# Graph attention with residual layer norm: transposed inputs, rows of four batches together, unrolled program, 32-bit adjacency

### What does this kernel compute?

```
x: (16, 512, 128) f32     adj: (16, 512, 512) f32 of 0 and 1     8 heads, D = 128
feat_proj = (x @ fc_w + fc_b), split into heads
logits    = q_i + k_j          q = feat_proj @ q_w + q_b,  k = feat_proj @ k_w + k_b
attn      = softmax(leaky_relu(logits + (1 - adj) * -1e9, 0.01))
out       = sigmoid(concat(attn @ feat_proj) @ fp_w + fp_b + x)
result    = layernorm(x + out)
```

### What does the change do?

The kernel is rewritten around other layouts. The host hands over x both ways, the transposed adjacency, fc_w transposed by head and some small constant matrices, so the transposes of x, of fc_w and of the adjacency leave the chip's program. The adjacency stays in 32-bit floats, in three buffers, loaded by the sync queue without a cast. The rows of logits of four batches lie in one 128-partition tile: maximum, exponential, clamp, the store to DRAM and the transposes into columns are done once for four batches (batch 0 has a copy of its own at the start). The loops are unrolled. Two PSUM banks hold projections instead of three, one is for the rows alone. On VectorE the inversion of a head's sums comes last in its place, behind the added mean and the statistics; on ScalarE a head is scaled in its own place instead of the next one's.

```diff
+            def load_adj(b):
+                sp.dma_start(adj[b % 3][:], adj_v[b]).then_inc(s_adj[b % 3], 16)
...
-            def transpose_adj(b, chunks=range(NC)):
-                q = b[0]
-                for ic in chunks:
-                    sp.dma_start_transpose(adjT[q][:, :, ic * P:(ic + 1) * P],
-                                           adj_in[q][:, ic, :]).then_inc(s_adjt[q], 16)
...
+            for b in range(BATCHES):
+                group = b // GROUP + 1
+                if b == 0:
+                    sp.wait_ge(s_min, 2)
+                    sp.dma_start(rows_dram[0], rows[:]).then_inc(s_rst, 16)
+                if b < LAST:
+                    sp.wait_ge(s_rst, 16 * (2 + (b + 1) // GROUP))
+                    if b > 0:
+                        sp.wait_ge(s_w, H * NC * b)
+                    for part in range(2):
+                        spread(b + 1, part)
+                if b + 2 < BATCHES:
+                    load_adj(b + 2)
...
+                    if not (b == LAST and h == H - 1):
+                        scale_head(b, h)
...
+            def rows_of(group):
+                pe.wait_ge(s_exp, group + 1)
+                pe.wait_ge(s_xT[group % 2], 16 * (group // 2 + 1))
+                for n in range(GROUP):
+                    m = pe.matmul(ps_rows[LANE * n:LANE * (n + 1), :], w_rows[:], xT_sb[group % 2][:, n, :],
+                                  start=True, stop=True)
+                m.then_inc(s_rows_ps, 1)
...
-                    t = pe.transpose(ps_misc[:, c * P:(c + 1) * P], x_in[q][:, c, :], ident[:])
-                t.then_inc(s_xt_ps, 1)
...
+            def columns(group):
+                pe.wait_ge(s_min, group + 2)
+                pe.wait_ge(s_cols, group + 1)
                 for c in range(NC):
-                    t = pe.transpose(ps_misc[:, c * P:(c + 1) * P], row_exp[:, c * P:(c + 1) * P], ident[:])
-                t.then_inc(s_bs_ps, 1)
+                    t = pe.transpose(ps_misc[:, P * c:P * (c + 1)], rows[:, c * P:(c + 1) * P], ident)
+                t.then_inc(s_cols_ps, 1)
...
+            rows_of(0)
+            for b in range(BATCHES):
+                group = b // GROUP + 1
+                for h in range(H):
+                    head(b, h)
+                    if b == 0:
+                        if h == 0:
+                            bias(0)
+                        if h == 2:
+                            columns(0)
+                        if h == 4:
+                            mean(0)
+                    if b % GROUP == 1 and group < GROUPS:
+                        if h == 0:
+                            rows_of(group)
+                        if h == 2:
+                            bias(group)
+                        if h == 6:
+                            columns(group)
+                    if b % GROUP == 2 and group < GROUPS and h == 2:
+                        mean(group)
+                    if b < LAST and 3 <= h <= 6:
+                        proj(b + 1, 2 * (h - 3))
+                        proj(b + 1, 2 * (h - 3) + 1)
...
+                                             scalar=t_cols[:, jc, h:h + 1], in1=adj[b % 3][:, jc, :], op0=ALU.max,
+                                             op1=ALU.mult).then_inc(s_w, 1)
```

More of the change, by code:

```diff
@@ L32, with graph_attention_resnorm @@
 from concourse import mybir
-def graph_attention_resnorm(nc, x, adj, fc_w, fc_b, q_w, q_b, k_w, k_b, fp_w, fp_b, out):
+H = 8
+LANE = 32
+K_ROW, B_ROW = H, 2 * H
+SLOPE = 0.01
+LOG_LIFT = 60 * math.log(2.0)
+def graph_attention_resnorm(nc, x, xT, adjT, fcT, fp, small, mats, out):
     F32 = mybir.dt.float32
-    BF16 = mybir.dt.bfloat16
     ALU = mybir.AluOpType
@@ L71, in sem @@
             return ctx.enter_context(nc.semaphore(name))
[L74 to L98, removed]
+        fcT_sb = sb("fcT", [P, H, D])
+        fp_sb = sb("fp", [P, H, D])
+        small_sb = sb("small", [P, P + 10])
+        mats_sb = sb("mats", [P, 3, P])
+        fcb_cols = small_sb[:, 0:P]
+        qk_w = small_sb[:, P:P + 2]
+        qk_b = small_sb[:, P + 2:P + 4]
+        row_scale = small_sb[:, P + 4:P + 5]
+        row_shift0 = small_sb[:, P + 5:P + 6]
+        minus_half = small_sb[:, P + 6:P + 10]
+        ident, pick_max, fpb = (mats_sb[:, n, :] for n in range(3))
+        w_rows = sb("w_rows", [P, LANE])
+        c_parts = sb("c_parts", [P, 4])
+        c_sum = sb("c_sum", [P, 1])
+        row_shift = sb("row_shift", [P, 1])
         V = sb("V", [P, H, D])
@@ L146, in graph_attention_resnorm @@
[L146 to L157, removed]
+        s_fc = [sem(f"fc_w_loaded{n}") for n in range(2)]
@@ new lines, in graph_attention_resnorm @@
+        s_fp = [sem(f"fp_w_loaded{n}") for n in range(2)]
+        s_small = sem("small_constants_loaded")
+        s_mats = sem("matrices_loaded")
+        s_xT0 = sem("first_xT_loaded")
+        s_xT = [sem(f"xT_group_loaded{n}") for n in range(2)]
+        s_x = [sem(f"x_loaded{n}") for n in range(3)]
+        s_adj = [sem(f"adj_loaded{n}") for n in range(3)]
+        s_rst = sem("rows_stored")
+        s_C = [[sem(f"C_broadcast{n}_{part}") for part in range(2)] for n in range(2)]
+        s_out = [sem(f"out_stored{n}") for n in range(2)]
@@ L165, in graph_attention_resnorm @@
[L165 to L171, removed]
+        s_const = sem("out_const_ready")
         s_rows_ps = sem("rows_in_psum")
-        s_kmax = sem("k_max_steps")
+        s_rmax = sem("row_max_ready")
+        s_bias_ps = sem("row_bias_in_psum")
@@ L174, in graph_attention_resnorm @@
         s_bias = sem("row_bias_ready")
[L175 to L183, removed]
+        s_exp = sem("rows_exp_ready")
+        s_min = sem("rows_clamped")
+        s_cols_ps = sem("cols_in_psum")
@@ L213, in graph_attention_resnorm, with acc_steps, scaled, cols_count @@
         x_v = x.rearrange("b (c p) d -> b p c d", p=P)
-        adj_v = adj.rearrange("b (c p) n -> b p c n", p=P)
+        xT_v = xT.rearrange("b c n -> c b n")
+        adj_v = adjT.rearrange("b (c p) n -> b p c n", p=P)
         out_v = out.rearrange("b (c p) d -> b p c d", p=P)
[L221 to L250, removed]
+        STEPS = H + 1
+        def acc_steps(b, h):
+            return STEPS * b + h + 1 + (h > MEAN_AFTER)
+        def scaled(b):
+            c, at = (first_cols, 0) if b == 0 else (cols[(b // GROUP) % 2], LANE * (b % GROUP))
+            return c[:, :, at + K_ROW:at + K_ROW + H], c[:, :, at + B_ROW:at + B_ROW + H]
+        def cols_count(b):
+            return 1 if b == 0 else 2 + b // GROUP
+        def head_out(h, cs):
+            v = ps_head[h % 2][:, :, 0:2 * COLS].rearrange("p a (c m) -> p a c m", m=COLS)
+            return v[:, :, :, cs]
         block = ctx.enter_context(nc.Block())
@@ L255, in _, with spread @@
         def _(sp):
+            def spread(b, part):
+                heads = slice(0, FIRST) if part == 0 else slice(FIRST, H)
+                src = first_dram if b == 0 else rows_dram[(b // GROUP) % 2][LANE * (b % GROUP):LANE * (b % GROUP) + H, :]
+                flat = src[heads, :].unsqueeze(0).rearrange("a h n -> a (h n)")
+                sp.dma_start(C_bc[b % 2][:, heads, :].rearrange("p h n -> p (h n)"),
+                             flat.broadcast_to([P, (heads.stop - heads.start) * N])).then_inc(s_C[b % 2][part], 16)
@@ new lines, in _ @@
+            sp.dma_start(xT_sb[0][:, 0, :], xT_v[:, 0, :]).then_inc(s_xT0, 16)
+            for n in range(2):
+                heads = slice(HALF * n, HALF * (n + 1))
+                sp.dma_start(fp_sb[:, heads, :], fp[:, heads, :]).then_inc(s_fp[n], 16)
+            load_adj(0)
+            sp.dma_start(x_in[0][:], x_v[0]).then_inc(s_x[0], 16)
+            sp.dma_start(xT_sb[0][:, 1:GROUP, :], xT_v[:, 1:GROUP, :]).then_inc(s_xT[0], 16)
+            sp.wait_ge(s_min, 1)
+            sp.dma_start(first_dram, first_rows[0:H, :]).then_inc(s_rst, 16)
@@ L375, in _ @@
[L375 to L388 removed]
+            pool.wait_ge(s_const, 1)
@@ new lines, in copy_mean, with copy_proj @@
+            def copy_mean(group):
+                act.wait_ge(s_mean_ps, group + 1)
+                if group > 1:
+                    act.wait_ge(s_acc, STEPS * GROUP * (group - 1))
+                act.activation(mean_out[group % 2][:], ps_misc[:].rearrange("p (b d) -> p b d", b=GROUP), ACT.Copy,
+                               scale=1.0 / N).then_inc(s_mean, 1)
+            def copy_proj(b, u):
+                half, jc = u // NC, u % NC
+                _, b_cols = scaled(b)
+                act.wait_ge(s_proj_ps, UNITS * b + u + 1)
@@ new lines, in _ @@
+            exp_rows(0)
+            for u in range(0, UNITS, 2):
+                copy_proj(0, u)
+            for b in range(BATCHES):
+                group = b // GROUP + 1
+                for h in range(H):
+                    if not (b == LAST and h == H - 1):
+                        scale_head(b, h)
+                    if b > 0:
+                        if h == 0:
+                            tanh(b - 1)
```

(294 more changed lines are left out.)

712 lines of the change are left out of this document (249 added, 463 removed).

### What did one profiled run look like?

How to read it: one execution, slowest core, us unless ns; L and a number is a source line. 1 busy time by engine, 2 the same in 40 slices (tenths; PEclk the granted TensorE clock), 3 DMA queues, 4 the chain that set the end, 5 groups by cost and what they waited for, 6 DMA issues and landing times.

```text
span 649.1 us, 14204 instructions
## 1 busy us (share of the span) xinstructions
PE 618.6 (95%) x4587; PEld 535.7 (83%) x4587; DVE 564.1 (87%) x1349; ACT 339.8 (52%) x1168; POOL 50.6 (8%) x57
## 2 busy tenths in 40 slices
PE   5869999999999999999999999999999999999993
PEld 3568888889888888988888898888878888898992
DVE  5796798978899888998989989898889979898895
ACT  3316366465555636565473655747365463746532
POOL 1200001010000101010010100101010010101001
PEclk9979999999999999999999999999999999999997
DMA  6637035071533507153160714416053440706001
GB/s 138 181 63 177 5 112 118 5 192 34 163 65 111 117 2 185 42 163 66 45 169 14 184 45 138 90 52 161 16 164 63 144 84 11 186 17 163 18 1 33
DMA packets 66755, 60.65 MB, mean 93 GB/s; under 512 B 36362, under 2 KB 62227, under 8 KB 64659
## 3 DMA queue, kind: packets, MB, share of 16 engines
q1 hardware_dynamic: 58258, 51.79, 28.0%
q0 software_dynamic: 8448, 8.39, 8.7%
HBM read 55.71 MB, written 4.46 MB: 93 GB/s over the span
## 4 chain that ended last, share of the span: by engine, by line
PE 52%; DVE 21%; issue 9%; SPq 7%; DMA 6%; ACT 3%; DVEq 1%; POOL 0%; POOLq 0%; ACTq 0%
PE ps_head L633 38%; DVE W L794 14%; PE ps_proj L595 10%; SPq L279 6%; DMA adjT<-adj_in 4%; DVE acc L822 3%; PE ps_misc L575 2%; ACT z L451 2%; ACT xT L414 1%; DVE row_sum L808 1%; DMA k_bc<-in_L_gnn_k_w 1%; PE ps_misc L580 1%; DVE row_inv L810 1%; SPq L293 1%; DVEq L242 1%
## 5 line engine op out<-in xcount | busy, mean ns | idle before, releaser
L633 PEld LDWEIGHTS ps_head<-G,W 128*128 128x128 f32 x4096 | 471.7, 193 | 42.5 <-issue 32.4
L633 PE MATMUL ps_head<-G,W 128*128 128x129 f32 x4096 | 479.8, 276 | 7.2 <-ACT z L451 5.4
L794 DVE SCALAR_TENSOR_TENSOR W<-R_bc,BS,adjT 128x512 f32<-128x512 f32 x512 | 359.8, 764 | 37.1 <-DMA adjT<-adj_in 24.5
L451 ACT ACTIVATE z<-ps_head,row_inv 128x128 f32<-128x128 f32 x508 | 146.2, 378 | 278.6 <-DVE row_inv L810 278.6
L432 ACT ACTIVATE G<-ps_proj,BS 128x128 f32<-128x128 f32 x496 | 136.1, 411 | 5.6 <-PE ps_proj L595 5.6
L595 PE MATMUL ps_proj<-V,xT 128*128 128x512 f32 x256 | 121.0, 595 | 0.0
L822 DVE TENSOR_TENSOR acc<-z,acc 128x512 f32<-128x512 f32 x111 | 75.7, 682 | 2.7 <-ACT z L451 2.7
L595 PEld LDWEIGHTS ps_proj<-V,xT 128*128 128x128 f32 x256 | 43.3, 191 | 32.4 <-issue 24.9
L361 POOL TENSOR_TENSOR rstd<-var_eps,minus_half 128x4 f32<-128x4 f32 x15 | 15.5, 1032 | 559.5 <-DVE var_eps L851 559.5
L808 DVE TENSOR_SCALAR row_sum<-ps_head 128x4 f32<-128x4 f32 x127 | 19.8, 156 | 13.3 <-PE ps_head L633 12.8
L810 DVE RECIPROCAL row_inv<-row_sum 128x4 f32<-128x4 f32 x127 | 22.6, 178 | 4.4
(11 more groups left out here) (84 smaller groups left out, 163.9 us busy)
## 6 DMA issues: line engine op xcount, KB each, us to landing
R_bc<-R_dram SPq DMA_DIRECT2D x16, 1536.0 KB, 7.7
adj_in<-in_adj POOLq DMA_DIRECT2D x16, 512.0 KB, 5.8
R_bc<-R_dram SPq DMA_DIRECT2D x16, 512.0 KB, 4.2
x_in<-in_x SPq DMA_DIRECT2D x16, 256.0 KB, 2.9
out<-result SPq DMA_DIRECT2D x15, 256.0 KB, 2.3
adjT<-adj_in SPq DMA_TRANSPOSE x64, 6.0
fcw<-in_L_gnn_fc_w SPq DMA_DIRECT2D x2, 256.0 KB, 4.1
fpw<-in_L_gnn_fp_w SPq DMA_DIRECT2D x1, 512.0 KB, 5.9
```

The costliest lines, as they stand in the source:

```text
L451: a = act.activation(z[h % 2][:, ic, :], head_out(h, slice(0, D))[:, ic // 2, ic % 2, :], ACT.Copy, scale=row_inv[h % 2][:, ic:ic + 1])
L633: m = pe.matmul(ps_head[h % 2][:, ic // 2, o:o + COLS], W[h % NP][:, jc, ic * P:(ic + 1) * P], G[b[0]][:, jc, h, :], start=jc == 0, stop=j ...
L794: dve.scalar_tensor_tensor(out=W[h % NP][:, jc, :], in0=R_bc[q][:, h, :], scalar=BS[q][:, jc, H + h:H + h + 1], in1=adjT[q][:, jc, :], op0 ...
```

### How long did it take before?

| | |
|---|---|
| median of 3 runs | 651.03 us (650.46 to 652.9) |
| profiled execution: time / span | 650.74 / 649.1 us |
| TensorE matmuls busy | 618.6 us (95%) |
| VectorE busy | 564.1 us (87%) |
| ScalarE / GpSimd busy | 339.8 us (52%) / 50.6 us (8%) |
| mean DMA traffic | 93 GB/s, 60.65 MB |

### Faster or slower?

New time over old: 0.9473, so faster.

The changed kernel takes 617.25 us (616.06 to 617.97) against 651.2 us: a ratio of 0.9473, 95% interval 0.9449 to 0.9497. Its span is 615.4 us against 649.1 us, 33.7 us less.

What follows compares the result with a forecast made beforehand. TensorE was taken to set the end from the third head on. 651.0 us, less 16.5 for transposes and 4.6 at the start, plus 2.5 for stalls, made about 632 us, 8 times in 10 between 620 and 644.

Steps and rivals of the forecast that it cites:

- x transposed by the host: TensorE, steady stretch: transposes of x leave, 10.1 us over 16 batches, of which 15 batches give 9.5 us.
- transposes of exponentials once for four batches: TensorE: these transposes take 10.1 us; four groups remain, about 2.5 us, so 7 us go in the steady stretch.
- stalls by late inversions and fewer banks: TensorE waiting on VectorE over heads 7, 0, 1 and 2: short stalls expected, 2 to 3 us in all.
- the rows of logits keep their number: TensorE's matmuls for rows of logits: their count stays the same, so no gain was counted for them.
- its head matmuls lose only 7.2 us to waits: TensorE from the third head on: 7.2 us of waits in the span, 5.4 us of it one for scaled z.
- 16.5 us: TensorE, steady stretch: the gain from removing transposes of x, 9.5 us, and most transposes of the exponentials, 7 us.
- the way to a slower end: Late inversions with two projection banks stall TensorE over 2.5 us in each of 15 batches, about 660 us; slower 0.05.
- The adjacency was judged right: VectorE: 32-bit adjacency should not slow a weight chunk; its 24.5 us of waits for transposed adjacency are hidden, removal gives nothing.
- the 4.6 expected: Start, before the third head at 43.1 us: lighter VectorE setup without fc_w transposes takes 4 to 5 us less.

### Why was the prediction wrong?

The prediction had the direction and the bound right and the size too small: 632 us, with a range that ended at 620, for a kernel that takes 617.25 us.

Main cause: TensorE sets the pace in both kernels, and the changed one gives it less to do and no gaps; the largest part, 10.4 us, is that the rows of logits of four batches now run side by side, and the prediction had put that at nothing. A batch takes 36.14 us instead of 38.18 us, which over 14 batches is 28.6 of the 33.7 us that the span lost. By part:

| over 14 batches, us | predicted | found | from |
|---|---|---|---|
| rows of logits of four batches side by side | 0 | 10.4 | 0.99 us a batch before, 0.25 after; put apart again in three of the four groups: 627.0 us |
| loops unrolled | 0 | 5.0 | unrolled alone: 38.18 to 37.82 us a batch, 647.3 us in all |
| x transposed by the host | 9.5 | 7.3 | on top of unrolling: 37.82 to 37.30 us a batch, 639.7 us in all |
| transposes of exponentials once for four batches | 7 | 4.5 | 0.43 us a batch before, 0.44 for four after (trace alone) |
| stalls by late inversions and fewer banks | -2.5 | 0 | TensorE shows no wait from 47 us to its last matmul |
| what is left | | 1.4 | not attributed |

The first row is confirmed in the changed kernel, the second and third in the kernel before; that they add up in one kernel is not shown by a run of its own.

- **The step that failed: "the rows of logits keep their number", and so were put at no gain.** The count was kept, the time was not. Each of the four matmuls writes another 32 of the 128 output partitions; standing together they took 1.06 us, as one of 48 columns did before. With the four spread over four places, each took 0.98 us from start to start and the kernel 627.0 us, 9.8 us more. So it is that they stand together, not that they are narrower. Standing together alone does not do it for full-width matmuls: two projections of 512 columns back to back took 1.72 us, 0.86 each. Four narrow ones into the same quarter were not tried. By "TensorEngine Tiling (Array Packing)" of the Trainium skill, section "Tiling Modes", the array can work as independent tiles of 32 columns that load weights and multiply in parallel; the trace agrees, with four for the time of one. The same section says that a change of tiling mode drains the engine; little room is left for it here, since the next head began 0.99 us after the start of the rows, 0.13 us more than one projection takes, and no run shows whether that is a drain.
- **The second step that failed: the loops were put at nothing, and "its head matmuls lose only 7.2 us to waits" was read from one group.** The idle time before the rows of logits, 5.3 us in a line of its own, was left out; 4.4 us of it were waits for ScalarE's copy of the transposed x. Unrolling alone took these from 4.4 to 0.2 us and the kernel before from 651.7 to 647.3 us. In the runs with loops VectorE stood still for about 2 us at a turn of the loop (12.1 us in six gaps before). That these gaps are what made the copy late is likely but not shown, since all engines were unrolled at once. "Runtime: NRT & Kernel Launch" of the Trainium skill, section "Instruction fetch mechanics", says that a taken branch out of the fetched window forces a fetch before execution goes on; a gap named "issue" with the loop and none without fits that, but no run here shows the fetch.
- **The transposes were priced by busy time, 16.5 us, and gave 11.8.** Busy time counts the overlap of a small group with the heads around it, and this excess of 4.7 us hid a part of what was left out. From the start of four transposes to the start of the next head it was 0.43 us, against 10.1 us / 16 = 0.63 us by busy time.
- **The stalls never came.** The prediction took 2 to 3 us for inversions that come last and, as the way to a slower end, over 2.5 us a batch and about 660 us; by its own terms that sum is 651.0 - 16.5 - 4.6 + 15 x 2.5, or 667 us. VectorE's busy time in a batch also shrank, from 34.2 us (479.2 / 14) to 33.0 us (264.2 / 8), and it waits 46.4 us for the sums of heads in all where it waited 12.8 us before, so an inversion that comes last in its place is still in time.
- **The adjacency was judged right.** With bf16 by GpSimd's queue instead, the changed kernel takes 619.2 us, the middle is the same length, and a chunk of W takes 0.71 us from either form. That VectorE's waits for the transposed adjacency were hidden fits too: TensorE waited 1.7 us for W in the whole kernel before, all of it ahead of the third head, and with the loops unrolled these waits of VectorE rose from 24.5 to 31.9 us while the kernel got faster. The host's transpose of the adjacency was not tried alone.
- **The start gave 2.5 us of the 4.6 expected.** Chunks of W there take 0.71 us instead of 1.03, but the sum of V over heads, 1.80 us, now stands between them. These are single executions: with the same start, the run with the rows apart began its third head at 40.18 us instead of 40.55. **The end gave 2.5 us that were not foreseen**: it is 8.7 us long from the last matmul instead of 11.2, since VectorE no longer waits 2.73 us there for the scaling of a head behind a normalization. With the scaling one place later on ScalarE, as before, the end was 9.5 us, so the order of the scaling is a part of it; the rest goes with an earlier normalization, by the traces alone. That run took 622.8 us mostly for other reasons, a start 1.4 us later and a stall of 1.88 us in the last batch with slower heads behind it.

### What carries over to other kernels?

Where an engine is busy to 95%, price small pieces between its main instructions by the distance from start to start in the timeline, and read the idle time before every group, not only before the largest. Matmuls with few output columns (32 here) are worth collecting: put four of them next to each other on different quarters of the output partitions. And do not take a hardware loop for free because the engine that sets the pace seems busy throughout: unrolling alone took 4.4 us here.

### What did the runs show of the hardware?

- Four 32-bit matmuls of 128 x 32 weights and 512 columns, each into another quarter of the output partitions, took 1.06 us together and 0.98 us each, from start to start, when something stood between them.
- With hardware loops of two batches VectorE stood still six times, for 1.9 to 2.2 us, with no wait that the trace shows; with the loops unrolled no such gap was left.
- After TensorE had waited 5.3 us for z, the next head took 6.71 us in the changed kernel instead of 3.57, at a granted clock of 0.59 from 40 to 48 us: a part of that stretch ran at the lower level, 1.2 GHz. The kernel before waited 5.4 us there and had the same 0.59. With the scaling one place later a wait of only 1.88 us, with TensorE busy before it, was followed by a granted clock of 0.86 in the stretch from 592 to 600 us, and of 0.50, the lower level, from 592 to 594 us.
